# First-layer projections as plain float32 matmuls from the loaded weights

**Profiler page.** One profiled execution on the slowest core, in us unless ns is written; L12 is line 12 of the kernel. 1 busy time (PEld: TensorE's weight loads), 2 busy tenths in 40 slices (PEclk: granted clock), 3 DMA queues, 4 the chain that ended last, 5 costly groups with the idle time before them and its releaser, 6 DMA issues.

```text
span 181.6 us, 2485 instructions; the slowest of 8 cores (177.0 to 181.6 us)
## 1 busy us (share of the span) xinstructions
PE 153.2 (84%) x797; PEld 118.9 (65%) x797; DVE 144.1 (79%) x209; ACT 112.8 (62%) x243; POOL 92.6 (51%) x63
## 2 busy tenths in 40 slices
PE   6399787969888989898997695793999999988894
PEld 6046565847756767676775472763979998865683
DVE  1128789999999999999998988687688886758731
ACT  2106574888897777686885437481099979888120
POOL 3114156568957676677479729354100086645700
PEclk9958999999999999999999999697599999999999
DMA  4899999999699999887998196019976840000001
GB/s 103 143 363 193 366 254 331 330 325 368 200 254 343 294 308 219 282 244 226 262 264 281 13 292 222 1 34 263 314 255 185 230 168 0 4 0 2 0 0 58
DMA packets 12653, 36.29 MB, mean 200 GB/s; under 512 B 1824, under 2 KB 2464, under 8 KB 12640
## 3 DMA queue, kind: packets, MB, share of 16 engines
q1 hardware_dynamic: 12592, 36.00, 66.4%
q0 software_dynamic: 48, 0.13, 0.2%
HBM read 35.87 MB, written 0.26 MB: 199 GB/s over the span
## 4 chain that ended last, share of the span: by engine, by line
DVE 35%; PE 17%; issue 17%; DMA 10%; ACT 8%; POOL 7%; SPq 5%; POOLq 0%; ACTq 0%; DVEq 0%
DVE ring_l L941 15%; DMA raw<-w_K 10%; DVE at_l L941 4%; ACT ring_h L731 3%; SPq L296 2%; POOL sm L1245 2%; ACT sm L764 2%; DVE sines L993 2%; ACT at_h L788 2%; PE ps_proj L332 1%; PE ps_proj L333 1%; PE ps_proj L334 1%; DVE pT_l L941 1%; DVE negmax L1017 1%; DVE staged L989 1%
## 5 line engine op out<-in xcount | busy, mean ns | idle before, releaser
L941 DVE TENSOR_TENSOR ring_l<-raw,ring_h 128x1024 fp32r<-128x1024 f32 (+2 forms) x45 | 72.4, 1629 | 2.2 <-ACT ring_h L731 2.0
L731 ACT ACTIVATE ring_h<-raw 128x1024 fp32r<-128x1024 f32 (+2 forms) x60 | 57.5, 983 | 17.7 <-DMA raw<-w_V 9.2
L941 POOL TENSOR_TENSOR ring_l<-raw,ring_h 128x1024 fp32r<-128x1024 f32 (+2 forms) x16 | 38.7, 2422 | 15.0 <-ACT ring_h L731 15.0
L1245 POOL TENSOR_TENSOR sm<-sm,rinv 128x256 f32<-128x256 f32 (+1 forms) x12 | 15.4, 1284 | 28.6 <-DVE rinv L1025 28.6
L332 PE MATMUL ps_proj<-ring_h,hid_h 128*128 128x512 f32 (+1 forms) x60 | 24.6, 410 | 5.6 <-DVE ring_l L941 4.9
L1229 POOL TENSOR_TENSOR staged<-staged,sines 128x512 f32<-128x512 f32 x10 | 16.6, 1663 | 12.1 <-DVE sines L993 12.0
L334 PE MATMUL ps_proj<-ring_h,hid_l 128*128 128x512 f32 (+1 forms) x60 | 22.7, 378 | 0.0
L333 PE MATMUL ps_proj<-ring_l,hid_h 128*128 128x512 f32 (+1 forms) x60 | 22.6, 377 | 0.0
L332 PEld LDWEIGHTS ps_proj<-ring_h,hid_h 128*128 128x128 f32 x60 | 11.3, 188 | 9.9 <-DVE ring_l L941 5.1
L339 PE MATMUL ps_y<-ring_h,at_h 128*128 128x512 f32 x39 | 16.8, 432 | 0.5 <-ACT at_h L788 0.5
L340 PE MATMUL ps_y<-ring_l,at_h 128*128 128x512 f32 x39 | 15.4, 395 | 0.0
(11 more groups left out here) (198 smaller groups left out, 318.6 us busy)
## 6 DMA issues: line engine op xcount, KB each, us to landing
raw<-w_q SPq DMA_DIRECT2D x16, 512.0 KB, 13.2
raw<-w_o SPq DMA_DIRECT2D x16, 512.0 KB, 8.1
raw<-w_r SPq DMA_DIRECT2D x8, 384.0 KB, 6.1
raw<-w_V SPq DMA_DIRECT2D x4, 512.0 KB, 12.0
raw<-w_p SPq DMA_DIRECT2D x4, 512.0 KB, 7.1
raw<-w_K SPq DMA_DIRECT2D x4, 256.0 KB, 7.4
raw<-w_K SPq DMA_DIRECT2D x2, 512.0 KB, 16.7
raw<-w_GU SPq DMA_DIRECT2D x2, 512.0 KB, 5.8
```

What stands on the lines that cost most here:

```text
L731: act.activation(half(parts(name)[0], h), half(raw_view(name), h), ACT.Copy).then_inc(s["w_hi"], 1)
L941: return eng.tensor_tensor(dst, src, hi.bitcast(F32), ALU.subtract)
L1245: pool.tensor_tensor(v, v, rinv[:, u % 2, :].unsqueeze(2).to_broadcast([P, 4, n]), ALU.mult).then_inc(s["probs"], 1)
```

**Timings so far.**

- median of 3 runs: 183.99 us (182.55 to 185.22)
- the profiled execution: span of its slowest core, core 0: 181.6 us
- PE (TensorE matmul) busy: 153.2 us, 84%
- DVE (VectorE) busy: 144.1 us, 79%
- ACT (ScalarE) busy: 112.8 us, 62%
- POOL (GpSimd) busy: 92.6 us, 51%
- chain of waits: DVE, PE, issue, DMA: 35%, 17%, 17%, 10% of the span
- splitting, low parts of the ring on DVE (line 941): 45 instructions, 72.4 us
- splitting, high parts of the ring on ACT (line 731): 60 instructions, 57.5 us
- splitting, low parts of the ring on POOL (line 941): 16 instructions, 38.7 us
- bytes read from HBM: 35.87 MB

**Task.**

```python
# L0 attention: 8 key/value heads and 32 query heads of 128; query = layernorm(x), key = value = ctx
q = (query @ Wq); k = (key @ Wk); v = (value @ Wv)
q = q * cos + _rotate_half(q) * sin
k = k * cos + _rotate_half(k) * sin
...
return softmax(mask(q k^T / sqrt(D))) v @ Wo
# L0 feed-forward, gate, up and down with int8-like quantized rows and weights
q = jnp.clip(jnp.round(xs / scale), -QMAX, QMAX)
acc = q @ w_q.T
return acc * x_scale * w_scale[None, :]
...
inter = jax.nn.silu(gate_out) * up_out
# L1 attention: 4 key/value heads of 96, keys and values of context and latents
k = (hidden @ Wk.T); v = (hidden @ Wv.T)
# L1 feed-forward: x @ kernel + bias, and two low-rank terms
```

**Patch.** The first layer's keys, queries and values are multiplied in plain float32 from the raw chunk; nothing of them is split, and the raw slot comes free when the matmuls are done. For keys and queries the weights are the stationary side (16 matmuls of 128x128 a job, instead of 12 of 128x512), so the result comes out turned: the cosines and sines are turned once, VectorE makes three products instead of two, and GpSimd's sum writes keys and queries straight where the scores read them. The turns through the identity and their copies go away. The second layer's context keys and values (KX, VX), and the latents' with the same weights, are float32 too, from tiles of their own. The gate and up weights are no longer multiplied by their scales on GpSimd: the gate's output is multiplied by both scale rows behind its matmul (two more VectorE steps). The clamp after rounding is left out. The output projection's low parts (o0 to o7) all move to VectorE; raw slots go from 5 to 6.

```diff
-WARM_FIRST, WARM_X, WARM_LAST = 7, 5, 9
+WARM_FIRST, WARM_X, WARM_LAST = 14, 5, 9
-RAW_SLOTS, RING_SLOTS = 5, 4
+RAW_SLOTS, RING_SLOTS = 6, 4
-WHOLE = ["K0", "A", "B"]
+WHOLE = ["K0", "V0", "q0", "q1", "K1", "q2", "V1"] + [f"q{_g}" for _g in range(OUT_LAG, G0)] + ["A", "B"]
-POOL_LO = [("q1", 1), ("V1", 1)] + [(SIDE[_i], 1) for _i in range(OUT_LAG, G0)]
-POOL_LO += [("KX", 0), ("KX", 1), ("VX", 1), ("r0", 0), ("r0", 1), ("p1", 0), ("p1", 1), ("p2", 0), ("p2", 1), ("p3", 1), ("KN", 1)]
-SCALED = [(n, h) for n in ("GU", "DN") for h in range(2)]
+POOL_LO = [("GU", 1), ("p1", 0), ("p1", 1), ("p2", 0), ("p2", 1), ("p3", 1), ("KN", 1)]
+SCALED = [("DN", h) for h in range(2)]
...
+        def pe_whole(pe, job, name, src, which=(0, 1)):
+            w_ = raw_view(name)
+            n = SHAPE[name][2]
+            for h in which:
+                if h == 0:
+                    proj_free(pe, job)
+                pe.wait_ge(*loaded(name, h))
+                for k in (2 * h, 2 * h + 1):
+                    last = pe.matmul(proj(job, n), src[:, k, :], w_[:, k, :], start=k == 0, stop=k == KE - 1)
...
+        def pe_heads(pe, name, src, heads=range(HPG)):
+            w_ = raw_view(name)
+            for i in heads:
+                for k in range(KE):
...
+                    last = pe.matmul(proj(name)[:, i * P:i * P + P], w_[:, k, i * P:i * P + P], src[:, k, :],
+                                     start=k == 0, stop=k == KE - 1)
...
             for i in range(2, G0):
-                pe_project(pe, f"q{i}", f"q{i}", 1, (0,))
-                pe_turn_staged(pe, f"q{i - 1}", D0)
-                pe_project(pe, f"q{i}", f"q{i}", 1, (1,))
+                pe_heads(pe, f"q{i}", x_f, (0, 1))
                 pe_scores(pe, i - 1)
+                pe_heads(pe, f"q{i}", x_f, (2, 3))
                 pe_probsT(pe, i - 2)
                 pe_side(pe, i, 0)
                 pe_attend(pe, i - 2)
...
-            pe_project(pe, "KX", "KX", 0)
+            pe_whole(pe, "KX", "KX", ctx_f)
...
-            pe_project(pe, "VX", "VX", 0)
+            pe_whole(pe, "VX", "VX", ctx_f)
...
         def dve_rope(dve, name):
...
+            dve.tensor_tensor(heads(staged_at(name)), heads(proj(name)), ropeT[:, 0, :].unsqueeze(1).to_broadcast([P, HPG, P]), ALU.mult)
+            for i in range(2):
+                to, of = slice(half_d * i, half_d * i + half_d), slice(half_d - half_d * i, D0 - half_d * i)
+                last = dve.tensor_tensor(heads(sines[to, n % 2, :]), heads(proj(name)[of, :]),
+                                         ropeT[to, 1, :].unsqueeze(1).to_broadcast([half_d, HPG, P]), ALU.mult)
...
             for i in range(2, G0):
...
+                    dve_lo(dve, f"o{i - OUT_LAG}", 0, 1)
+                dve_max(dve, i - 1)
                 dve_rope(dve, f"q{i}")
-                dve_max(dve, i - 1)
...
+                dve_pT(dve, i - 2)
                 dve_rinv(dve, i - 1)
+                dve_attn(dve, i - 2)
...
-            dve.tensor_scalar(gate_xs, gate_xs, rscale[:, 0:1], ROUND, ALU.mult, ALU.add).then_inc(f["scaled_gate"], 1)
-            dve.wait_ge(f["scaled_gate"], 1)
             for h in range(2):
-                clamp(dve, gate_xs[:, E // 2 * h:E // 2 * h + E // 2]).then_inc(f["q_gate"], 1)
+                v = gate_xs[:, E // 2 * h:E // 2 * h + E // 2]
+                dve.tensor_scalar(v, v, rscale[:, 0:1], ROUND, ALU.mult, ALU.add).then_inc(f["q_gate"], 1)
...
+            dve.scalar_tensor_tensor(g_out, ps_a[:, 0, 0:INTER], qscale[:, 0:1], row["s_gate_up"][:, 0:INTER], ALU.mult, ALU.mult)\
+               .then_inc(f["gate"], 1)
+            dve.tensor_tensor(u_out, g_out, row["s_gate_up"][:, INTER:2 * INTER], ALU.mult).then_inc(f["gate_up"], 1)
...
-            dve.tensor_scalar(xi, xi, rscale[:, 2:3], ROUND, ALU.mult, ALU.add).then_inc(f["iscaled"], 1)
-            dve.wait_ge(f["iscaled"], 1)
-            clamp(dve, xi).then_inc(f["iq"], 1)
+            dve.tensor_scalar(xi, xi, rscale[:, 2:3], ROUND, ALU.mult, ALU.add).then_inc(f["iq"], 1)
...
         def pool_rotate(pool, name):
...
+                dst = qT[:, u % 2, :].rearrange("p (b h q) -> p h b q", b=NB, h=HPG)
...
+            pool.tensor_tensor(dst, cosines, sines_, ALU.add).then_inc(s["rotated"], 1)
```

More of the change, by code:

```diff
@@ L107, in build @@
         ring_l = sb("ring_l", [P, RING_SLOTS, 2048], F32R)
[L108 to L111, removed]
+        kept = sb("kept", [P, 2, KE * G1 * D1])
+        ctx_f = sb("ctx_f", [P, KE, P])
+        x_f = sb("x_f", [P, KE, P])
+        hid_h = sb("hid_h", [P, KE, P], F32R)
+        hid_l = sb("hid_l", [P, KE, P], F32R)
         xres = sb("xres", [P, E])
@@ L166, in build @@
         k0_loaded = [sem(f"k0_loaded{k}") for k in range(KE)]
+        kept_loaded = [[sem(f"kept_loaded{i}_{h}") for h in range(2)] for i in range(len(KEPT))]
         s = {n: sem(n) for n in [
@@ L195, in raw_view @@
             rows_, blocks, cols = SHAPE[name]
-            return raw[0:rows_, NAMES.index(name) % RAW_SLOTS, 0:blocks * cols].rearrange("p (k n) -> p k n", k=blocks)
+            at = kept[:, KEPT.index(name), :] if name in KEPT else raw[:, RAWS.index(name) % RAW_SLOTS, :]
+            return at[0:rows_, 0:blocks * cols].rearrange("p (k n) -> p k n", k=blocks)
         def parts(name):
             rows_, blocks, cols = SHAPE[name]
[L201 to L204, removed]
+            both = (t[0:rows_, SPLIT.index(name) % RING_SLOTS, 0:blocks * cols] for t in (ring_h, ring_l))
             return tuple(t.rearrange("p (k n) -> p k n", k=blocks) for t in both)
@@ L255, in staged_free @@
             if n >= 2:
-                eng.wait_ge(s["turn_ready"], TURNS.index(STAGED[n - 2]) + 1)
+                last = STAGED[n - 2]
+                if last in ROTATED:
+                    eng.wait_ge(s["rotated"], ROTATED.index(last) + 1)
+                else:
+                    eng.wait_ge(s["turn_ready"], TURNS.index(last) + 1)
         def scores_bank(u):
@@ L286, in load_weight @@
         def load_weight(sp, name):
[L287 to L294, removed]
-            for h in range(2):
+            for h in range(2):
+                if name in KEPT:
+                    sp.dma_start(half(raw_view(name), h), half(w[name], h)).then_inc(kept_loaded[KEPT.index(name)][h], 16)
+                    continue
+                n = RAWS.index(name)
+                if n >= RAW_SLOTS and h == 0:
+                    last = RAWS[n - RAW_SLOTS]
+                    if last in WHOLE:
+                        sp.wait_ge(s["raw_used"], WHOLE.index(last) + 1)
+                    else:
+                        split_done(sp, last)
                 sp.dma_start(half(raw_view(name), h), half(w[name], h)).then_inc(raw_loaded[n % RAW_SLOTS][h], 16)
         def loaded(name, h):
-            n = NAMES.index(name)
+            if name in KEPT:
+                return kept_loaded[KEPT.index(name)][h], 16
+            n = RAWS.index(name)
             return raw_loaded[n % RAW_SLOTS][h], 16 * (n // RAW_SLOTS + (n % RAW_SLOTS != 0))
@@ L348, in x_lo_ready, with pe_project @@
             return s["turn_taken"], TURNS.index(name) + 1
-        def hid(k, src):
-            return hid_h[:, k, src, :], hid_l[:, k, src, :]
-        def pe_project(pe, job, name, src, which=(0, 1)):
+        def pe_project(pe, job, name, which=(0, 1)):
             wh, wl = parts(name)
@@ L361, in pe_project @@
                 for k in (2 * h, 2 * h + 1):
-                    last = three(pe, proj(job, n), hid(k, src), (wh[:, k, :], wl[:, k, :]), k == 0, k == KE - 1)
+                    last = three(pe, proj(job, n), (hid_h[:, k, :], hid_l[:, k, :]), (wh[:, k, :], wl[:, k, :]), k == 0, k == KE - 1)
             if 1 in which:
[L364 to L388, removed]
+                last.then_inc(s["ring_used"], 1)
@@ new lines, in pe_whole @@
+        def pe_whole(pe, job, name, src, which=(0, 1)):
[7 more added lines that the diff above has]
+                    last = pe.matmul(proj(job, n), src[:, k, :], w_[:, k, :], start=k == 0, stop=k == KE - 1)
+            if 1 in which:
+                last.then_inc(s["raw_used"] if job in WHOLE else s["proj_ready"], 1)
@@ new lines, in pe_heads @@
+        def pe_heads(pe, name, src, heads=range(HPG)):
+            w_ = raw_view(name)
+            for i in heads:
+                for k in range(KE):
+                    if i == 0 and k == 0:
+                        proj_free(pe, name)
+                    if i == 0 and name == "K0":
+                        pe.wait_ge(k0_loaded[k], 16)
+                    elif i == 0 and k % (KE // 2) == 0:
+                        pe.wait_ge(*loaded(name, k // (KE // 2)))
+                    last = pe.matmul(proj(name)[:, i * P:i * P + P], w_[:, k, i * P:i * P + P], src[:, k, :],
+                                     start=k == 0, stop=k == KE - 1)
+            if HPG - 1 in heads:
+                last.then_inc(s["raw_used"], 1)
@@ L399, in pe_turn_staged @@
         def pe_turn_staged(pe, name, dim):
```

(119 more changed lines are left out.)

188 lines of the change are left out of this document (65 added, 123 removed).

**Effect.** The edit cost 2.0% of the run time.

The changed kernel took 187.19 us, median of 5 runs (185.12 to 193.05), against 183.93 us (182.55 to 185.22) for the kernel before: ratio 1.020, 95% interval 1.012 to 1.028. That is slower, clear of the noise; whether by over 2% is open. The ratio leaves out the profiled execution (193.05 us) and the one of 185.12 us, in each of which some of the cores ran over 1% longer than the rest at a lower granted clock. No execution was free of low clocks: in two of the other four all eight cores were granted 0.84 to 0.87, and in the last two (187.55 and 185.12 us) only some of them were, which by themselves took 182 to 186 us.

The account below looks back on a forecast made before the run. The prediction took VectorE to set the first layer's pace before the change and TensorE after it. Gains of about 1, 4, 2.5 and 1.5 us, less up to 1, were summed to 8 of 184 us: 176 us, range 170 to 182.

Parts of the forecast that it names:

- The step that failed: First layer's float32 jobs on TensorE: a job of 16 matmuls is 32 instructions, 3.5 us at the full clock.
- TensorE's half clock: Ten keys and queries jobs cost 3.5 us more each; a third at half clock: 189 us; slower by over 2%: 0.07.
- the early gain of 4: First layer, start through group 2, where each chunk need only land: 4 us gained.
- VectorE then falls well below 8 us a group, and TensorE sets the pace: First layer's groups: without the splitting of keys, queries and values, VectorE is under 8 us a group and TensorE bounds.
- A group stays near 8.4 to 8.8 us: First layer: a group takes 8.4 to 8.8 us instead of 8.84, about 1 us gained over the last five groups.
- The start through group 2 gains 4 us, from the last queries to the norm 2.5: First layer, where VectorE's queue held TensorE up: 4 us gained early, 2.5 us from last queries to the layer's norm.
- The feed-forward gains 1.5 us, less up to 1: Feed-forward: clamp and some rounding go, gate scaling comes: 1.5 us gained, less up to 1 for slower float32 context values.
- The rest stays: Everything outside the first layer and the feed-forward: no change in time.

**Why the prediction was wrong.**

**The main cause.** In the first measurement TensorE's granted clock was 0.81 for 126 to 174 us of the profiled execution on every core, and the kernel took 187.19 us. The same kernel with no stretch at 0.81 took 177.51 us and 177.02 us when it was measured again on two chips (the second and the third of the experiments; which chip the first measurement used is not known), a ratio of 0.965 and 0.963 to the kernel before. One execution of the first measurement shows the same side by side: cores 0 and 1, granted 0.86, took 183.2 and 182.2 us, the other six, granted 0.98 or more, 169.9 to 175.1 us. At 0.81 TensorE holds 76% of the chain of waits (48% at the full clock), so nearly all of the lower clock's cost shows: some 10 us. The kernel before has no stretch at 0.81 in its trace, and took 183.5 to 184.1 us everywhere.

**The forecast.** It said 176 us, 170 to 182, and 0.77 for faster by over 2%. The step that failed is the one that priced the float32 jobs "at the full clock", with only one rival, "TensorE's half clock", as in the rows of the kernel before. A level between the two was not in the forecast. Its rival named 189 us and the clock as the way there, but by the wrong level: what came was 0.81, and not the half, so its nearness to 187.19 us is luck. By its own terms (176 us, plus the early gain of 4, plus 3.5 us for a third of ten jobs) that rival comes to some 191 to 192 us, and not to 189.

**What sets the limit off, as far as the runs show.** The cause stays open. The limit came only in kernels with the change's float32 work: in the first measurement, and on the chip of the first experiments for 8 to 15 us from about 25 us on, both with seven warm-up matmuls in front instead of fourteen and with the queries' weights as the moving side. On that chip it did not come in the kernel before with its TensorE filled to 30.00 us of 30 by fp32r matmuls, nor in the changed kernel with the first layer's rows multiplied by zero. That fits the Trainium skill, page TensorE: Matmul & The Clock Gate, Part 1, which calls the limiter current-driven and so data-dependent, and says that all-zero operands do not trip it. But on the second and the third chip real rows met no limit either (177.51 us, and 177.02 us beside 176.49 us with zeroed rows), so data alone do not decide. Nor is it tied to a core's own query jobs: in the first measurement core 0 fell to 0.81 at about 14 us, before its first query job at 20.81 us. How long it holds, 0, 8 to 15 or 126 to 174 us, differs with the chip or the occasion. Not shown: that zeroed rows would be free where it holds that long, and whether it is the chip that makes it hold.

**"VectorE then falls well below 8 us a group, and TensorE sets the pace": right in the main.** From 30 to 60 us VectorE is busy 18 to 22 us where it was busy 29.89. TensorE is busy 29.69 us at 0.81, but 28.45 us at the full clock, where it still waits 0.60 us for VectorE in each group.

**"A group stays near 8.4 to 8.8 us": too low.** At the full clock a group takes 9.08 us (scores at 54.29 and, three groups on, 81.53 us, on the third chip's core 0), longer than the 8.84 us before. The 32 instructions of a query job came at the 0.11 us forecast (16 of them from 64.12 us, 2.00 us with the last one's own end). What was left out is the wait of 0.60 us for the probabilities' low part, behind the longer rotation.

**"The start through group 2 gains 4 us, from the last queries to the norm 2.5": the first came to 3, the second to nothing.** At the full clock (third chip, core 0, against core 0 of the trace before) the scores of the fourth group start at 54.3 us instead of 59.1; 1.8 of these 4.8 us only come from their new place in the middle of a query job (16 instructions at 0.11 us), so 3.0 us are gained. Three groups at 0.24 us more each take 0.7 us back, and the stretch to the last group's scores 0.5 us more (7.3 instead of 5.0 us, of which 1.8 us is the half job that was moved behind the scores); these start 1.8 us earlier (88.8 instead of 90.6). From there to the norm it is 15.6 us instead of 14.9: VectorE, first in first out, still has low parts of weights ahead of the norm's statistics, two of them from 99.45 to 104.39 us, the moment at which the statistics start. Of the 7.5 us forecast for the first layer 1.2 us are left (norm at 104.4 instead of 105.6).

These two low parts are slow beside work that the change itself gave to GpSimd, a low part of the gate and up weights. Third chip, one execution, core 0 and then core 1 (low parts on VectorE, statistics, GpSimd's low part):

```profile
99.45 5.02 DVE L925 TENSOR_TENSOR ring_l<-raw,ring_h 128x1024 fp32r<-128x1024 f32 x2
104.39 0.69 DVE L941 BATCH_NORM_STATS2 stats<-ps_y 128x6 f32<-128x512 f32 x1
100.66 2.72 POOL L925 TENSOR_TENSOR ring_l<-raw,ring_h 128x1024 fp32r<-128x1024 f32 x1 [0.60 <-ACT ring_h L739]
...
97.99 2.35 DVE L925 TENSOR_TENSOR ring_l<-raw,ring_h 128x1024 fp32r<-128x1024 f32 x2
101.46 0.70 DVE L941 BATCH_NORM_STATS2 stats<-ps_y 128x6 f32<-128x512 f32 x1 [1.12 <-PE ps_y L351]
99.32 3.25 POOL L925 TENSOR_TENSOR ring_l<-raw,ring_h 128x1024 fp32r<-128x1024 f32 x1 [1.47 <-ACT ring_h L739]
```

On core 0 GpSimd's instruction begins before the second of the two and ends at 103.38 us; the two take 5.02 us and hold the statistics up. On core 1 VectorE is at its second already (99.12 us); the two take 2.35 us, the statistics wait for TensorE, and from the last scores (87.46 us) to the norm it is 14.0 us instead of 15.6. Cores 1 and 3, the two where they take 2.35 us, have spans of 170.8 and 170.9 us against 173.7 to 174.8 us on the other six.

**"The feed-forward gains 1.5 us, less up to 1": far too small.** From the norm's statistics to the next norm's it takes 16.4 us instead of 23.0 on core 0, 6.6 us less, and the 15.9 us at a clock of 0.81 (the profiled execution's core 7) are as short. The trace before and then the third chip's, both on core 0:

```profile
112.39 1.78 DVE L1082 TENSOR_SCALAR sm<-sm,rscale 128x512 f32<-128x512 f32 x1
114.21 0.83 DVE L1071 TENSOR_SCALAR sm<-sm 128x256 f32<-128x256 f32 x3
110.33 3.56 POOL L941 TENSOR_TENSOR kept_l<-raw,kept_h 128x768 fp32r<-128x768 f32 x2
120.91 3.65 POOL L941 TENSOR_TENSOR ring_l<-raw,ring_h 128x768 fp32r<-128x768 f32 x2 [2.10 <-ACT ring_h L731]
...
110.33 0.62 DVE L1073 TENSOR_SCALAR sm<-sm,rscale 128x256 f32<-128x256 f32 x2
117.64 0.35 DVE L1100 TENSOR_SCALAR sm<-sm,rscale 128x256 f32<-128x256 f32 x1
121.98 1.19 POOL L1200 TENSOR_TENSOR rstd<-veps,mhalf 128x1 f32<-128x1 f32 x1 [12.81 <-DVE veps L945]
```

The rounding that is left fell from 1.53 to 0.35 us, though it does the same on the same shape, and the first rounding from 1.78 us for 512 columns to 0.62 us for two halves. In the trace before, GpSimd was splitting weights of the second layer at just those times (context keys from 110.33 to 113.89 us beside the first rounding at 112.39; queries from 120.91 to 124.56 us beside the second rounding and its clamp, 121.37 to 124.71 us); in the third chip's trace GpSimd does nothing between 109.2 and 122.0 us. The trace before has the contrast within itself: three clamps of 128x256 take 0.83 us together at 114.21, with GpSimd idle from 113.89 to 116.97 us, and the one beside GpSimd takes 1.77 us. The Trainium skill, page SBUF — State Buffer, section "SBUF: two separate sides", says that VectorE's two-port instructions and GpSimd take turns at a shared pair of ports, the loser waiting for a whole instruction; the two traces agree. No run put the work back alone, so this is read from the traces and not tested.

**"The rest stays": 0.9 us longer at the full clock** (42.1 instead of 41.2 us from the second attention's norm to the last feed-forward's), and 46.9 us at 0.81.

The three stages sum to 1.2 + 6.6 - 0.9 = 6.9 us, and the third chip measured 7.0 (183.98 to 177.02). So the forecast's 176 us lies 1 to 1.5 us under what the change takes at the full clock, by terms that missed on both sides: 6 us too much in the first layer, 5 to 6 us too little in the feed-forward. That the sum comes so near is luck.

**What to carry to other kernels.**

Work moved from VectorE to TensorE is bought at TensorE's clock, and on all eight cores this clock is not a constant of the kernel: where the change makes TensorE hold the chain, price the sum once more with the matmuls at 0.81, and time it on more than one chip before believing either sign. This change read 1.020 in its first measurement and 0.965 and 0.963 in two later ones. Look for the granted clock before any other row when a kernel with a busier TensorE disappoints. And when an instruction of VectorE takes several times what its shape takes elsewhere, look at what GpSimd does beside it. By these traces (no run tested it alone), freeing GpSimd beside such instructions was worth more than the clamp that was removed, and a low part given to GpSimd at the end of the first layer cost the gain forecast there.

**What was not expected of the hardware.**

- A granted clock of 0.81, steady over some 160 us on cores 0 and 1, and from about 55 us on core 3, with cores of one die entering it at different times of their own spans. In one execution of the first measurement cores 0 and 1 were granted 0.86 and cores 2 to 7 0.98 or more, with spans of 182 to 183 us against 170 to 175. The Trainium skill, page TensorE: Matmul & The Clock Gate, Part 1, says that the limiter takes the whole die; these rows show part of a die at the lower clock, and the measurement decides.
- It can let go under the same load: with seven warm-ups it held some 15 us on core 0 and 8 us on core 7 in one execution, and the float32 query jobs went on.
- A VectorE instruction on 128x256 floats took 0.35 us alone and 1.53 to 1.77 us while GpSimd worked. Two low parts of 128x1024 took 2.35 us on two cores and 4.8 to 5.6 us on the other six in one execution, where GpSimd's own low part began before the second of them.
